# Seven block products for eight in the q and k projections of six heads, with the residual stream parked in DRAM

**Trace summary.** The page is one execution under the profiler, slowest core; times in us unless marked ns, Lnnn a source line. Parts: engine busy times, 40 slices in busy tenths (PEclk is TensorE's granted clock), DMA queues, the critical chain, the costliest instruction groups (busy, mean ns, idle before and its releaser), DMA issues.

```text
span 2683.2 us, 43278 instructions; the slowest of 8 cores (2666.9 to 2683.2 us)
## 1 busy us (share of the span) xinstructions
PE 2541.8 (95%) x12252; PEld 1119.9 (42%) x12252; DVE 1872.9 (70%) x2459; ACT 1267.7 (47%) x2111; POOL 755.8 (28%) x584
## 2 busy tenths in 40 slices
PE   4999999999998999999989999999999989999999
PEld 1444444434443444444434344444444433444444
DVE  5678868757667767767866678686666767677754
ACT  3334535457676233444532435444677752243443
POOL 1146562100000104633222565440000010156123
PEclk8999999999999999999999999999999999999999
DMA  7785222201001158672377852222110113685423
GB/s 203 213 266 189 92 93 79 48 17 33 17 1 48 64 188 267 189 220 79 113 224 238 259 172 78 79 79 42 23 17 17 19 46 104 197 264 163 152 79 126
DMA packets 58076, 321.80 MB, mean 120 GB/s; under 512 B 6528, under 2 KB 6656, under 8 KB 25088
## 3 DMA queue, kind: packets, MB, share of 16 engines
q1 hardware_dynamic: 43648, 281.29, 32.7%
q0 software_dynamic: 14208, 37.75, 6.4%
HBM read 251.92 MB, written 83.89 MB: 125 GB/s over the span
## 4 chain that ended last, share of the span: by engine, by line
PE 71%; DVE 12%; issue 6%; DMA 4%; POOL 4%; ACT 2%; DVEq 0%; SPq 0%; POOLq 0%; ACTq 0%
PE ps L694 20%; PE ps L666 13%; PE ps L640 10%; PE ps L772 6%; PE ps L815 4%; PE ps L768 4%; DMA xn<-wall 4%; PE ps L829 4%; DVE wb L1260 3%; PE ps L739 2%; DVE wb L1296 2%; POOL pb L1641 2%; POOL tC L1626 1%; PE ps L846 1%; PE ps L565 1%
## 5 line engine op out<-in xcount | busy, mean ns | idle before, releaser
L694 PE MATMUL ps<-arena,wb 128*128 128x512 bf16 x3584 | 792.5, 380 | 12.5 <-DVE R L1371 7.5
L666 PE MATMUL ps<-xn,wb 128*128 128x512 bf16 x2528 | 569.4, 385 | 24.2 <-DVE wb L1260 19.7
L694 PEld LDWEIGHTS ps<-arena,wb 128*128 128x128 bf16 x3584 | 349.0, 98 | 453.4 <-issue 43.4
L1260 DVE SCALAR_TENSOR_TENSOR wb<-ps,oddc,xn 128x512 bf16<-128x512 f32 x496 | 336.2, 742 | 173.0 <-PE ps L565 93.3
L1662 POOL TENSOR_TENSOR R<-R,pb 128x512 f32<-128x512 f32 x192 | 259.2, 1353 | 630.1 <-ACT pb L1063 568.8
L1157 ACT ACTIVATE pb<-ps,negm 128x512 bf16<-128x512 f32 (+3 forms) x640 | 369.2, 622 | 124.2 <-PE ps L815 70.3
L666 PEld LDWEIGHTS ps<-xn,wb 128*128 128x128 bf16 x2528 | 248.3, 99 | 341.6 <-issue 58.7
L1040 ACT ACTIVATE arena<-ps,small 128x512 bf16<-128x512 f32 x320 | 217.7, 686 | 318.4 <-PE ps L666 318.1
L1296 DVE TENSOR_TENSOR wb<-wb 128x1024 bf16<-128x1024 bf16 x352 | 300.5, 888 | 57.8 <-PE ps L694 41.3
L640 PE MATMUL ps<-xn,wb 128*128 128x512 bf16 x1344 | 294.1, 379 | 8.6 <-ACT pb L993 3.1
L772 PE MATMUL ps<-xn,wb 128*128 128x512 bf16 x1024 | 252.1, 381 | 3.6 <-ACT arena L1123 1.4
(11 more groups left out here) (132 smaller groups left out, 2790.4 us busy)
## 6 DMA issues: line engine op xcount, KB each, us to landing
xn<-wall SPq DMA_DIRECT2D x124, 1024.0 KB, 7.2
kept<-wb SPq DMA_DIRECT2D x64, 1024.0 KB, 9.7
wb<-kept SPq DMA_DIRECT2D x64, 1024.0 KB, 5.0
wb<-wall POOLq DMA_DIRECT2D x16, 1024.0 KB, 8.6
outT<-R POOLq DMA_DIRECT2D x24, 512.0 KB, 10.9
R<-xT SPq DMA_DIRECT2D x16, 512.0 KB, 13.5
R<-xT POOLq DMA_DIRECT2D x16, 512.0 KB, 15.1
outT<-R SPq DMA_DIRECT2D x16, 256.0 KB, 6.5
```

What stands on the lines that cost most here:

```text
L666: m = pe.matmul(ps[i][:, :], wt[:, cc * 512 + i * 128: cc * 512 + (i + 1) * 128], xsl(st, cc, t0 + nh * 512), start=(cc == 0), stop=(cc == ...
L694: m = pe.matmul(ps[b][:, :], wt[:, x % 2 * 512 + x // 2 * 128: x % 2 * 512 + x // 2 * 128 + 128], act_block(blk, x), start=(pos in (0, 1, ...
L1260: i = dve.scalar_tensor_tensor(wt[:, c0:c0 + 512], ps[4][:, :], odd[:, n * 8 + cc: n * 8 + cc + 1], f32_half(feed, half)[:, k * 512:(k + 1 ...
```

**Starting point.**

- time, median of 3 runs: 2862.09 us (2686.59 to 2956.28)
- time of the profiled execution: 2684.98 us
- span of the profiled execution, slowest core: 2683.2 us (others from 2666.9)
- mean granted TensorE clock of the cores: 0.988 to 0.992
- busy TensorE, VectorE, ScalarE, GpSimd: 2541.8 us (95%), 1872.9 (70%), 1267.7 (47%), 755.8 (28%)
- chain that ended last, by engine: PE 71%, DVE 12%, issue 6%, DMA 4%, POOL 4%, ACT 2%
- GpSimd add of 128x512 f32 (L1662): 1353 ns, x192
- HBM read, written: 251.92 MB, 83.89 MB

**Computes.**

```python
def _L0_attn_ref(x, gamma, w_qkv, w_out):     # gamma = 1
    l2 = jnp.sqrt(jnp.sum(x * x, axis=-1, keepdims=True))
    xn = x / jnp.maximum(l2, 1e-12) * DIM ** 0.5 * gamma
    qkv = jnp.einsum('bnc,fc->bnf', xn, w_qkv).reshape(b, n, 3, HEADS, DIM_HEAD)
    q, k, v = (qkv[:, :, 0], qkv[:, :, 1], qkv[:, :, 2])
    sim = jnp.einsum('bihd,bjhd->bhij', q * DIM_HEAD ** -0.5, k)
    sim = jnp.where(causal_mask, neg, sim)
    out = jnp.einsum('bhij,bjhd->bihd', jax.nn.softmax(sim, axis=-1), v)
    return jnp.einsum('bnf,cf->bnc', out.reshape(b, n, DIM_INNER), w_out)

def _L0_ffn_ref(x, W1, b1, W2, b2, scale):
    ...  # m1, m2: low-rank products made from 16 tokens of x
    h = gelu(einsum('bsd,hd->bsh', x, W1) + scale * einsum('bsd,bhd->bsh', x, m1) + b1)
    return einsum('bsh,oh->bso', h, W2) + scale * einsum('bsh,boh->bso', h, m2) + b2

x = x + 0.5 * _L0_ffn_ref(_layernorm(x), W1, b1, W2, b2, scale)   # x: 16 x 2048 x 1024, f32
x = x + _L0_attn_ref(_layernorm(x), gamma, w_qkv, w_out)          # 8 heads of 128
x = x + 0.5 * _L0_ffn_ref(_layernorm(x), W1, b1, W2, b2, scale)   # hidden size 4096
```

**Patch.** For heads 2 to 7 q and k are no longer projected one after the other. The two weight slabs of a head (q, k), each split into two halves of four channel chunks, times two groups of 512 tokens, each split in the same way, make a product of 2x2 by 2x2 blocks, and it is done with seven block products (four matmuls each) for eight. Each pair of groups takes seven units `pp` in two PSUM banks: partial sums stay in a bank while ScalarE copies them out between units (`part`, f32, for all but the last unit, which goes straight to its place), and GpSimd adds two parts for three of the four outputs (`pair_add`). GpSimd also forms the four sums of weights of each head (`slab_sums`), and VectorE the four sums of normalized activations of each pair (`pair_sums`, 128x2048 bf16 each), once per sequence, right behind the last layer norm and ahead of the first squares. The sums and parts lie in `R`: the residual stream is written to DRAM in two halves during and after `f1` (`park`) and read back after the last projection (`unpark`). The numbers of units per query block are rebalanced.

```diff
+PAIR = (("raw", "q", 0, "x", 0, 0), ("raw", "q", 4, "x", 4, 0), ("sum", None, 1, "t", 1, 0), ("sum", None, 0, "t", 0, 0),
+        ("sum", None, 2, "t", 2, 0), ("sum", None, 3, "x", 4, 1), ("raw", "k", 4, "t", 3, 0))
+OPENS = (0, 1, 3)
+MADE = {1: ("q", 0, 0, 1), 4: ("k", 1, 4, 3), 5: ("q", 1, 2, 5)}
...
+LATER = norms_of(1) + pair(2, 0, 1) + pair(2, 1) + norms_of(2) + pair(3, 0, 2) + pair(3, 1) + norms_of(3)
+LATER += v_halves(0, 2) + [("bound", 3)] + v_halves(2, 7) + [("ssum", 4)] + v_halves(7, 8)
+LATER += pair(4, 0) + [("ssum", 5)] + pair(4, 1) + norms_of(4) + v_halves(8, 10) + [("bound", 4)] + v_halves(10, 16)
+LATER += pair(5, 0) + [("ssum", 6)] + pair(5, 1) + norms_of(5)
+LATER += pair(6, 0, 5) + [("ssum", 7)] + pair(6, 1) + norms_of(6)
+LATER += pair(7, 0, 6) + pair(7, 1) + norms_of(7) + [("pad",), ("pad",), ("bound", 7)]
+
+HALVES = [(6, 5, 6, 6), (6, 5, 6, 6), (6, 5, 6, 6), (6, 5, 6, 6), (6, 6, 6, 6), (5, 4, 4, 5), (5, 4, 3, 0), (0, 0, 6, 10)]
...
+        if item[0] == "pp":
+            _, h, pr, u = item
+            self.open = u < 6
+            self.add(item, 1.0)
+            if u in MADE:
+                kind, nb = MADE[u][:2]
+                self.after(3.0 if u < 5 else 2.2, ("sq", kind, h, 2 * pr + nb))
+            if u == 6:
+                self.after(1.6, ("sq", "k", h, 2 * pr))
...
+        def t_sum(pr, i):
+
+            return R[:, (4 * pr + i) * S:(4 * pr + i) * S + NT].bitcast(BF16)
+
+        def s_sum(h, i, c=None):
+
+            c0 = (2 * (h % 2) + i // 2) * S + NT + 256 * (i % 2)
+            s4 = R[:, c0:c0 + 256].bitcast(BF16)
+            return s4 if c is None else s4[:, c * 128:(c + 1) * 128]
+
+        def k_square(nb):
+
+            c0 = (6 + nb // 2) * S + NT + 256 * (nb % 2)
+            return R[:, c0:c0 + 256].bitcast(BF16)
+
+        def part(u):
+
+            return R[:, u * S + NT + 512:u * S + NT + 1024]
...
+                    if what == "pp":
+                        _, h, pr, u = item
+                        left, kind, i, right, v, n = PAIR[u]
+                        bank_free(b)
+                        if left == "raw":
+                            wt = attn_slab(pe, seq, h // 4, "qk".index(kind))
+                        else:
+                            pe.wait_ge(g["sx"].sem, g["sx"].at((seq, h, i)))
+                        if right == "t":
+                            pe.wait_ge(g["tx"].sem, g["tx"].at((seq, pr, v)))
+                        for c in range(4):
+                            w = s_sum(h, i, c) if left == "sum" else wt[:, (i + c) * 512 + (h % 4) * 128:
+                                                                        (i + c) * 512 + (h % 4) * 128 + 128]
+                            x = t_sum(pr, v)[:, c * 512:(c + 1) * 512] if right == "t" else xsl(
+                                "at", v + c, (2 * pr + n) * 512)
+                            m = pe.matmul(ps[b][:, :], w, x, start=(u in OPENS and c == 0), stop=(c == 3),
+                                          skip_group_check=(u not in OPENS))
+                        m.then_inc(g["proj_mm"].sem, g["proj_mm"].up((seq, "pp", h, pr, u)))
+                        freed[b] = ("proj_ev", (seq, "pp", h, pr, u))
...
+                    if what == "pp":
+                        _, h, pr, u = item
+                        if (h, pr, u) == (2, 0, 0):
+                            act.wait_ge(g["pk1"].sem, g["pk1"].at((seq, CC - 1)))
+                        before = (seq, h - 1 + pr, 1 - pr)
+                        if u in (0, 2, 3) and (h, pr) != (2, 0):
+                            act.wait_ge(g["qka"].sem, g["qka"].at(before + (("q0", "q", "k")[(0, 2, 3).index(u)],)))
+                        act.wait_ge(g["proj_mm"].sem, g["proj_mm"].at((seq, "pp", h, pr, u)))
+                        if u in (0, 1, 2, 5):
+                            i = act.mul(part(u), ps[b][:, :], float(SCALE_ATTN))
+                        elif u < 6:
+                            i = act.copy(part(u), ps[b][:, :])
+                        else:
+                            if h >= 3 and pr == 0:
+                                act.wait_ge(g["pv_mm"].sem, g["pv_mm"].at((seq, LAST_G[4 * (h - 3) + 3])))
+                            k0 = kcol(h, 1024 * pr)
+                            i = act.copy(arena[:, k0:k0 + 512], ps[b][:, :])
+                        i.then_inc(g["proj_ev"].sem, g["proj_ev"].up((seq, "pp", h, pr, u)))
...
+                    if oc == 0 and qb < 3:
+                        dve.wait_ge(g[f"rk{qb}"].sem, g[f"rk{qb}"].at((seq, CC - 1)))
...
+                def pair_sums(seq, pr):
+
+                    b11, b21, b12, b22 = (xn[:, (2 * pr + i // 2) * 4096 + i % 2 * 2048:
+                                             (2 * pr + i // 2) * 4096 + i % 2 * 2048 + 2048] for i in range(4))
+                    if pr == 0:
+                        dve.wait_ge(g["pk0"].sem, g["pk0"].at((seq, CC - 1)))
+                    normed(dve, "at", seq, (2 * pr + 1) * 512, CC - 1)
+                    for i, (out, x, y) in enumerate(((0, b12, b11), (2, b22, b12), (1, b22, t_sum(pr, 0)),
+                                                     (3, b21, t_sum(pr, 1)))):
+                        if i >= 2:
+                            dve.wait_ge(g["tx"].sem, g["tx"].at((seq, pr, (0, 1)[i - 2])))
+                        dve.tensor_sub(t_sum(pr, out), x, y).then_inc(g["tx"].sem, g["tx"].up((seq, pr, out)))
...
                 ln_apply("at", seq, 1536)
+                for pr in range(2):
+                    pair_sums(seq, pr)
...
+            def slab_sums(seq, h):
+                wq, wk = (attn_slab(pool, seq, h // 4, n) for n in range(2))
+                a11, a12, a21, a22 = (w[:, 2048 * i:2048 * (i + 1)].rearrange("p (c r) -> p c r", c=4)[
+                    :, :, (h % 4) * 128:(h % 4) * 128 + 128] for w in (wq, wk) for i in range(2))
+                s1, s2, s3, s4 = (s_sum(h, i).rearrange("p (c r) -> p c r", c=4) for i in range(4))
+                if h == 2:
+                    pool.wait_ge(g["pk1"].sem, g["pk1"].at((seq, CC - 1)))
+                if h >= 4:
+                    pool.wait_ge(g["proj_mm"].sem, g["proj_mm"].at((seq, "pp", h - 2, 1, 6)))
+                sx = g["sx"]
+                pool.tensor_add(s1, a21, a22).then_inc(sx.sem, sx.up((seq, h, 0)))
+                pool.tensor_sub(s3, a11, a21).then_inc(sx.sem, sx.up((seq, h, 2)))
+                pool.wait_ge(sx.sem, sx.at((seq, h, 0)))
+                pool.tensor_sub(s2, s1, a11).then_inc(sx.sem, sx.up((seq, h, 1)))
+                pool.wait_ge(sx.sem, sx.at((seq, h, 1)))
+                pool.tensor_sub(s4, a12, s2).then_inc(sx.sem, sx.up((seq, h, 3)))
+
+            def pair_add(seq, h, pr, u):
+
+                kind, nb, one, two = MADE[u]
+                for c in (one, two):
+                    pool.wait_ge(g["proj_ev"].sem, g["proj_ev"].at((seq, "pp", h, pr, c)))
+                if kind == "q" and h >= 5 and pr == 0:
+                    pool.wait_ge(g["pv_mm"].sem, g["pv_mm"].at((seq, LAST_G[15])))
+                if kind == "k" and h >= 3 and pr == 0:
+                    pool.wait_ge(g["pv_mm"].sem, g["pv_mm"].at((seq, LAST_G[4 * (h - 3) + 3])))
+                o0 = qcol(h, 2 * pr + nb) if kind == "q" else kcol(h, (2 * pr + nb) * 512)
+                pool.tensor_add(arena[:, o0:o0 + 512], part(one), part(two)).then_inc(
+                    g["qka"].sem, g["qka"].up((seq, h, pr, kind if nb else "q0")))
+
+            def attn(seq):
+                attn_weights(seq, 1)
+                attn_weights(seq, 2)
+                for item in SCHED:
+                    if item[0] == "ssum":
+                        slab_sums(seq, item[1])
+                    if item[0] == "pp" and item[3] in MADE:
+                        pair_add(seq, *item[1:])
+                    if item == ("proj", "v", 0, 15, 1):
+                        attn_weights(seq, 3)
+                    if item == ("pp", 3, 1, 6):
+                        attn_weights(seq, 4)
+                        attn_weights(seq, 5)
+                    if item == ("proj", "v", 1, 15, 1):
+                        attn_weights(seq, 6)
+                    if item == ("pp", 7, 1, 6):
+                        attn_weights(seq, 7)
...
+            def park(seq, ti):
+                for oc in range(CC):
+                    added(sp, seq, "f1", oc, ti * NT)
+                    added(sp, seq, "f1", oc, ti * NT + 512)
+                    pk = g[f"pk{ti}"]
+                    sp.dma_start(parked[seq][oc][:, ti * NT:(ti + 1) * NT], rsl(oc, ti * NT, NT)).then_inc(
+                        pk.sem, pk.up((seq, oc)))
+
+            def unpark(seq):
+                sp.wait_ge(g["proj_mm"].sem, g["proj_mm"].at((seq,) + LAST_PROJ))
+                for n, (t0, w) in enumerate(((0, 512), (512, 512), (NT, NT))):
+                    if n == 0:
+                        sp.wait_ge(g["pk0"].sem, g["pk0"].at((seq, CC - 1)))
+                    if n == 2:
```

(111 more changed lines are left out.)

60 lines of the change are left out of this document (29 added, 31 removed).

**Forecast.** The prediction took TensorE to bound the kernel where the change acts. From 2685 us it took 20.7 for saved matmuls and added 10 for activation sums, 5 for evictions and 1 for parking: 2680 us, range 2662 to 2712.

**Outcome.** The kernel now needs 2.3% more time.

The changed kernel took 2745.7 us (median; 2743.17 at the lowest) and is slower than the kernel before: the ratio is 1.023, with a 95% interval of 1.0196 to 1.0264, some 62 us. A few runs of either kernel were disturbed and lie far above the others (the median of before, 2774.34 us, is made of two such and two of 2679.74 and 2686.59); the ratio leaves them out.

A forecast was written before the change was run, and what follows sets the result against it.

The forecast's parts named there:

- The gain: Projections of q and k: 28 matmuls for 32 per pair of token groups, 96 fewer, at most 20.7 us off.
- The sums of activations ahead of head 0's squares: After VectorE's last normalization: eight sums take about 10 us, TensorE stands about 5 us per sequence, 10 us added.
- parking the residual stream in DRAM: Transfers of the residual stream, moved through stretches of little traffic: 1 us added.
- one cost: Interleaved attention, short query blocks: TensorE waits a few tenths for ScalarE to copy out banks, some 5 us in all.
- the rival: Evictions hold TensorE: each of 168 units stands 0.3 us, 50 us added, 2725 us; no separate chance given.
- room for its adds: Interleaved attention: GpSimd, almost never busy before, can take the added adds; no time was counted for them.

**Why the prediction was wrong.**

The forecast was 2680 us, within 2662 to 2712, a hair faster than before; the kernel took 2745.7, 2.3% more.

**What held.** The gain was bounded by 96 matmuls of 0.216 us, 20.7 us, and could not be more. The sums of activations ahead of head 0's squares were put at 10 us of VectorE and 5 us of standing TensorE per sequence: the eight sums ran from 529.06 to 538.6 us, TensorE stood 3.47 us before the norms of head 0, and the block of projections ahead of the first score grew by 5.4 and 4.2 us. That parking the residual stream in DRAM would cost little (1 us) agrees with the stages outside attention, which together differ by about 2 us; no run left the parking out.

**The step that failed.** For the interleaved part (scores and products with v mixed with the units of seven products) the sum had one cost: 5 us of TensorE waiting for ScalarE's evictions between units; the rival priced the same wait at 50 us. In the trace no listed wait of a unit ended with ScalarE, yet this part took 24.8 and 24.6 us more. The waits were for VectorE, which the sum put at nothing here. The change also took the norms of q and k out of the gaps between projections, where each had a bank to itself with projections going on in the other, and set both back to back behind the last unit of a head. The forecast has no term for that.

**The main cause.** TensorE now stands for VectorE: it is idle 42.5 us of the interleaved part of a sequence, where it was idle 18.6. VectorE works in order, and closes each query block with a copy, a reciprocal of 3.35 us and a multiplication. Where that falls between two steps of the norm chain (squares, norm matmuls, reductions that free the banks), the chain is late by some 4.7 us. In the kernel before, TensorE then had a projection for the other bank: a reduction of head 3 came 3.8 us after its norm matmuls and TensorE did not stand. After the change it stands, in waits of up to 5.9 us. With the reciprocal replaced by a cheap multiplication in both kernels, the interleaved part was 2.5 us longer than that of the kernel before, in place of 24.8, and the whole loss 20 us in place of some 62 (2669.36 against 2649.26 us). With the norm chain of heads 2 to 7 left out of both, it was 30 us (2681.16 against 2650.71). So about two thirds of the loss need the reciprocal, and half needs the chain of those heads. Taking the reciprocal out also lightens VectorE as a whole (131.6 us busy in the first interleaved part, for 214.2); that it is the place in the queue that matters is read from the timelines. The two cuts overlap, and what is left of one is not what is left of the other.

**Why it is not the distance alone.** Moving the norms of the changed kernel further behind the last products took 16 us of waits per sequence away in front of them and put 13 us behind them, and the time stayed (2743.27 us). Moving the norms of the kernel before close to the last products, still q and k apart, cost nothing (2677.16 us). That the filled pair of banks is what exposes the lateness is read from the timelines; no run gave the norms a bank of their own, and none put empty slots on both sides of them.

**Why the saved matmuls do not show.** The forecast took 0.216 us off for each saved matmul and left TensorE's clock out. Two rows of units, four matmuls each, the first from the kernel with the norms moved further behind, after a wait of 4.88 us, the second from the changed kernel in the midst of a run:

```profile
617.04 1.87 PE L869 MATMUL ps<-xn,wb 128*128 128x512 bf16 x4 [4.88 <-DVE nrm L1668]
```

```profile
765.01 1.03 PE L866 MATMUL ps<-xn,wb 128*128 128x512 bf16 x4
```

The granted clock was 0.50 in the first row, the lower of TensorE's two levels (1.2 GHz for 2.4), and 1.00 in the second. The mean granted clock of the interleaved part fell from 0.98 to 0.94: 0.06 of 322 us against 0.02 of 297 us is 13 us per sequence, an estimate, and more than the 48 saved matmuls (48 times 0.216 is 10.4). So the lower clock and the saving about cancel, TensorE's busy time is 0.8 us longer, and the 24.8 us that the part lost are nearly all idle time (42.5 less 18.6).

**GpSimd.** The forecast said that it had room for its adds. It had, but its work slows VectorE's: the squares of bf16, 0.42 us each before, took 0.63 to 0.76 on average, and 0.42 to 0.57 with most of GpSimd's pieces cut narrow. That kernel was some 10 us faster (2733.82 us). The Trainium skill ("GPSIMD Engine Reference", Specifications) says that GpSimd shares its SBUF interfaces with VectorE and contends with VectorE instructions that have two SBUF inputs; the squares are such, and the trace agrees: those of k took 0.70 us on average in the changed kernel, for 0.42 where GpSimd was idle. One wait of TensorE in each sequence, 5.10 and 5.17 us ahead of the norms of k of head 1, has no reciprocal before it: four squares take 4.28 us there while GpSimd forms the sums of weights of head 3, and the granted clock of the 6.3 us behind it is 0.54. So a part of the loss, some 10 us of waits in both sequences, is GpSimd's rather than the reciprocal's; this is read from the timeline, since no run cut those sums.

Of the 20 us that stay without the reciprocal, about 11 lie in the blocks of projections (70.2 and 68.0 us against 63.7 and 63.8), where the sums of activations are, and 5 in the interleaved parts, where the norms of k of head 1 still wait 5.11 us; the rest was not looked into.

**What to carry to other kernels.**

A change that saves matmuls by a tighter order must be costed at the places where its order waits for an engine that works in order: list what else is in that engine's queue between two steps of the chain, take the longest piece, and ask whether TensorE has a bank and a product to go on with meanwhile. A gap that a loose order hid can cost twice when it is bared: the wait, and a lower clock behind it. Before moving such a chain, look at the wait on both of its sides, since what is taken from in front of it can come back behind it.

**What the runs showed of the hardware.**

- VectorE's reciprocal of 128x512 f32 takes 3.35 us, its other f32 operations of that size about 0.69. The Trainium skill ("VectorE: DVE Perf Modes", First, the fixed hardware budget) says that the reciprocal is an iterative division with a repeat count of 8; no run shows the inside, and the trace shows only that it is about five times as long.
- A square on VectorE can take far longer beside GpSimd than its mean tells. In the changed kernel, behind head 0's norms:

```profile
551.53 1.16 POOL L1881 TENSOR_TENSOR R<-wb 128x512 bf16<-128x512 bf16 x1
551.71 2.38 DVE L1659 TENSOR_TENSOR rstd<-arena 128x512 bf16<-128x512 bf16 x1 [1.74 <-ACT arena L1248]
552.65 1.15 POOL L1883 TENSOR_TENSOR R<-R,wb 128x512 bf16<-128x512 bf16 x1
```

  The square starts inside one GpSimd operation and ends 0.29 us after the next is done, 2.38 us for 0.42. The Trainium skill ("Trainium Architecture — The Big Picture", What this means for kernel authors) calls the port pair that VectorE and GpSimd share an exclusive lock and not a split of bandwidth; this row looks like that, and does not show it.
- In the changed kernel and in the one with its norms moved further behind, four matmuls took 1.86 or 1.87 us behind waits of 2.91, 4.41 and 4.88 us, at a granted clock of 0.50; behind others, of 2.88 and 3.63 us, they took 1.02. The length of a single wait did not decide it in these rows. Six waits of at most 1.7 us, in the kernel before with its norms set early, left its time unharmed.
